# Local attention's probabilities normalised before they are transposed, and a values product that comes out turned, in a fused five-layer kernel on one core

## The chip, the core and the metric

The kernel runs on one core of one Trainium2 chip. The metric is the device time of one execution in microseconds (us), lower is better. Engines are named as in the profile: PE is TensorE (PEld its weight loads), DVE is VectorE, ACT is ScalarE, POOL is GpSimd, SP is the engine that issues most of the transfers.

## What is computed

The input is 2048 tokens of 128 features, all float32. Six stages follow one another, called F S F M U M in the kernel: F is a pair of transformer layers, S a state-space layer, M a mixture of eight experts, U a gated unit. The change lies in the F stages, which run twice, and a little in S. One layer of F is, cut to what matters:

```python
h = shift_token(x)                     # second half of the features comes from the token before
q, k, v = split(h @ wqkv, 3)           # 8 heads of 64
q, k = l2norm(q) * qs, l2norm(k) * ksc
q, k = rotary_xpos(q, k)
sim  = einsum('bhwid,bhwjd->bhwij', 8 * q, look_around(k))   # windows of 64 queries, 128 keys
sim  = where(mask, -big, sim)
attn = softmax(sim)
x = x + einsum('bhwij,bhwjd->bhwid', attn, look_around(v)) @ wo
h = layernorm(shift_token(x)) * lg + lb
a, g = split(h @ w1 + b1, 2)
x = x + (a * gelu(g)) @ w2 + b2
```

S is a layer norm, a linear recurrence over the tokens (written as chunks of 64 tokens, with a scan that carries the state from chunk to chunk) and a product with an output matrix.

## The kernel before, in words

Activations lie feature by token: a tile is 128 features by 512 tokens, a *chunk*, and there are four chunks (NCH). Everything on chip is in one SBUF tensor, `arena`, and one PSUM tensor, `banks`, of eight banks of 512 floats; so the profile's names for operands are always these two, and operations are told apart by their line. The order of the work is written out by hand: each engine has its own in-order program, and semaphores tie them together.

One F stage is a loop over 32 *steps* and eight more for the tail. A step `s` stands for one pair of heads (`hp = s % 4`) of one chunk of one layer (`g = s // 4`, eight groups). Four steps make a *group*. The work on one pair of heads is spread over five steps, so that in each step every engine works on several pairs of heads at different depth:

- step n: PE projects q and k (`project`, L552), ACT squares them (L1004) and copies them out (L999), PE sums the squares (L603), ACT takes the inverse root (L1013, L1016). Transfers turn halves of q and k about (`SWAP`) and spread the inverse norms over partitions (`rstd`); POOL makes the cosine product (L1691 is the sum of cosine and sine parts, L1680 the cosine product).
- step n+1: DVE makes the sine product (`rotate`, L1318), POOL adds (`rotated`).
- step n+2: DVE multiplies by the inverse norms (`normalise`, L1303 and L1304, all operands in SBUF). PE writes the mask into banks 3 and 4 (`masks`, L569) and adds the scores (`scores`, L580): rows are queries, columns keys, four tiles of 128x128 for each of the two heads. DVE takes the row maximum (`maximum`, L1310) and subtracts it on the way to SBUF (`subtract`, L1324). PE transposes the eight tiles back into banks 3 and 4 (`transpose_scores`, L627).
- step n+3: ACT takes the exponential of the transposed scores (`evacuate_scores`, L991, two of 128x512), PE multiplies with the values (`values`, L595): stationary the probabilities, moving 65 columns, 64 of V and one of ones, which gives the row sum. Banks 5 and 6 hold queries by features. DVE takes the reciprocal of the row sums (L1331) and scales (`divide`, L1334).
- step n+4: PE transposes the result to features by tokens (`transpose_out`, L558), ACT copies it out (L1009).

To this each step of a group adds one thing: hp 0 the layer norm ahead of the gated layer (`mlp_norm`; PE L645 and L657, ACT L1044, L1050, L1052, DVE L1380, L1383), hp 1 its first product in three blocks (`hidden`, PE L673 and L680, ACT's GELU L1027, DVE L1343), hp 2 the values' projection for the chunk (`project_v`, PE L620, ACT L1036, DVE's shifted copy L1348 and L1349), hp 3 the second product of the gated layer and the attention's output product (PE L692 and L634, DVE L1369 and L1357). Where an instruction at the head of an engine's queue waits, everything behind it on that engine waits too. The exponential and the GELU need different tables on ACT (ACT_TABLE_LOAD).

Ahead of the 32 steps all four chunks go through the first layer norm (PE L525 and L529, ACT L969, L974, L977, DVE L1291). In S, PE makes 256 small products into banks 4 to 7 (L752), DVE scans them in two pieces of two banks for each half of the partitions (L1447), and PE goes on (L764); POOL makes a table of decays (L1725, L1731) with ACT's exponentials (L958).

The condition under which PE may write the mask of the next pair of heads, and with it everything behind:

```python
after(pe, pt_evac, 2 * n)      # masks: both exponentials of the pair before are out of banks 3 and 4
```

## Time and profile before

| | |
|---|---|
| median of 3 runs | 1258.79 us (1258.54 to 1263.29) |
| the profiled execution, whole | 1265.98 us |
| its span, first to last instruction | 1264.2 us |
| PE busy | 1030.9 us, 82% |
| DVE busy | 739.5 us, 58% |
| ACT busy | 681.2 us, 54% |
| POOL busy | 527.6 us, 42% |
| first F stage | about 19 to 400 us |
| S stage | about 400 to 475 us |
| second F stage | about 475 to 850 us |

Busy time is the union of an engine's instructions. Instructions of one engine overlap at their ends, so a row's duration is a little longer than the distance to the next row; that distance is the time an operation takes from its engine. "[1.40 <-DVE arena L1324]" behind a row says that the engine was idle for 1.40 us before it and what ended the wait.

### The profile page before, as it was taken

To read this page: it belongs to the slowest core of one execution; us is meant where nothing else is said; L and a number is where in the kernel's file an instruction comes from. 1 tells how busy PE (TensorE), PEld (TensorE's weight loads), DVE (VectorE), ACT (ScalarE), POOL (GpSimd) and SP (SyncE) were. 2 spreads that over 40 slices of the span, in tenths; PEclk is the share of its full clock that TensorE was granted. 3 is DMA by queue.
4 is the path that set the end of the run, shared out by engine and by line. 5 is a ranking of instruction groups with operands and counts; after the bars stand their busy time and mean duration, and the time that the engine had idled before them with its cause. 6 is when DMAs were issued, how large, how long until landed. Compare 5 with 4: busy or idle time off the path is not lost. (4 is left out here: it accounts for less than half of the span.)

```text
span 1264.2 us, 25908 instructions
## 1 busy us (share of the span) xinstructions
PE 1030.9 (82%) x9078; PEld 635.6 (50%) x9078; DVE 739.5 (58%) x1625; ACT 681.2 (54%) x1292; POOL 527.6 (42%) x405
## 2 busy tenths in 40 slices
PE   5789999999998686899999999987149976814995
PEld 1445555555553282555555555533139952414885
DVE  2577777767684463777676767753814426571442
ACT  4567667667646615665755766534126635503561
POOL 2675455554422532554444443400645510074441
PEclk9899999999999878999999999998569987956998
DMA  9895334454337002544444443303112230011223
GB/s 337 265 307 117 87 88 99 102 135 98 90 78 100 1 3 63 124 110 92 102 102 102 98 97 89 90 18 150 42 51 65 65 92 0 18 46 51 56 65 117
DMA packets 88943, 120.57 MB, mean 95 GB/s; under 512 B 20368, under 2 KB 72336, under 8 KB 87920
## 3 DMA queue, kind: packets, MB, share of 16 engines
q1 hardware_dynamic: 82256, 96.84, 32.1%
q0 software_dynamic: 6272, 20.44, 4.4%
q8 instruction: 75, 1.23, 0.4%
q10 hardware_dynamic: 288, 1.63, 0.3%
q14 instruction: 52, 0.43, 0.1%
HBM read 63.21 MB, written 22.11 MB: 67 GB/s over the span
## 5 line engine op out<-in xcount | busy, mean ns | idle before, releaser
L1691 POOL TENSOR_TENSOR arena<-arena 128x1024 f32<-128x1024 f32 x64 | 150.9, 2357 | 325.2 <-DVE arena L1318 321.9
L1680 POOL TENSOR_TENSOR arena<-arena 128x1024 f32<-128x1024 f32 x64 | 150.9, 2358 | 51.0 <-ACT arena L999 51.0
L552 PE MATMUL banks<-arena 128*128 128x512 f32 x256 | 126.2, 617 | 14.8 <-ACT arena L999 8.6
L1663 POOL DMA_INDIRECT moe_rows<-arena x64 | 64.8, 1012 | 170.6 <-DVE arena L1516 152.0
L991 ACT ACTIVATE arena<-banks,arena 128x512 f32<-128x512 f32 x128 | 80.8, 681 | 97.0 <-PE banks L627 96.6
L1310 DVE TENSOR_REDUCE arena<-banks 128x4 f32<-128x512 f32 x128 | 82.6, 688 | 79.9 <-PE banks L580 79.2
L1670 POOL DMA_INDIRECT moe_outs<-arena x78 | 81.5, 1045 | 103.6 <-DVE arena L1580 58.4
L1172 ACT ACTIVATE arena<-banks,arena 128x128 f32<-128x128 f32 x312 | 89.0, 369 | 61.9 <-PE banks L843 59.7
L1318 DVE TENSOR_TENSOR arena<-arena 128x1024 f32<-128x1024 f32 x64 | 78.2, 1222 | 25.5 <-DMA arena<-arena 25.3
L1004 ACT ACTIVATE arena<-banks 128x1024 f32<-128x1024 f32 x64 | 65.7, 1026 | 50.3 <-PE banks L552 49.5
L853 PE MATMUL banks<-arena 128*128 x624 | 86.6, 282 | 5.5 <-ACT arena L1172 4.8
L999 ACT ACTIVATE arena<-banks,arena 128x512 f32<-128x512 f32 x128 | 80.7, 686 | 16.9 <-DMA arena<-arena 16.9
L843 PE MATMUL banks<-arena 128*128 128x128 f32 x624 | 86.2, 283 | 2.3 <-ACT arena L1163 2.0
L595 PE MATMUL banks<-arena 128*64 128x65 f32 x2048 | 87.5, 228 | 0.2
L595 PEld LDWEIGHTS banks<-arena 128*64 128x64 f32 x2048 | 70.0, 137 | 33.6 <-issue 33.2
L835 PE MATMUL banks<-arena 128*128 128x128 f32 x78 | 22.6, 290 | 75.8 <-DMA arena<-moe_rows 75.7
L1324 DVE TENSOR_TENSOR arena<-banks,arena 128x512 f32<-128x512 f32 x128 | 82.0, 683 | 0.0
L853 PEld LDWEIGHTS banks<-arena 128*128 128x128 f32 x624 | 76.4, 193 | 10.2 <-issue 9.1
L627 PEld LDWEIGHTS banks<-arena 128*128 128x128 f32 x512 | 59.9, 141 | 42.4 <-issue 31.2
L843 PEld LDWEIGHTS banks<-arena 128*128 128x128 f32 x624 | 79.4, 199 | 2.8 <-ACT arena L1163 2.2
L627 PE MATMUL banks<-arena 128*128 128x128 f32 x512 | 68.4, 275 | 9.4 <-DVE arena L1324 9.4
L580 PE MATMUL banks<-arena 64*64 64x128 f32 x2048 | 71.6, 278 | 5.1 <-DVE arena L1304 4.7
(199 smaller groups left out, 1986.2 us busy)
## 6 DMA issues: line engine op xcount, KB each, us to landing
arena<-arena SPq DMA_DIRECT2D x256, 128.0 KB, 3.8
arena<-rstd SPq DMA_DIRECT2D x128, 256.0 KB, 4.3
moe_rows<-arena POOLq DMA_DIRECT2D x12, 903.0 KB, 7.1
arena<-moe_rows SPq DMA_DIRECT2D x78, 64.5 KB
arena<-in_rot SPq DMA_DIRECT2D x4, 1024.0 KB, 11.5
arena<-in_mw SPq DMA_DIRECT2D x2, 2048.0 KB, 11.3
arena<-moe_outs SPq DMA_DIRECT2D x16, 256.0 KB, 5.1
arena<-ssm_a SPq DMA_DIRECT2D x4, 512.0 KB, 5.8
```

Of the source, the lines that this page charges most:

```text
L552: mm(bank[k], w_qkv[d][:, w0:w0 + P], src, start=True, stop=True).then_inc(proj, 1)
L595: last = mm(bank[5 + e][r0:r0 + WIN, t * VW:(t + 1) * VW], PRT[:, e, w * WIN:(w + 1) * WIN], (VS if w % 2 == 0 else V)[:, t, 2 * hp + e, : ...
L627: last = nc.tensor.transpose(bank[3 + e][:, t * P:(t + 1) * P], PR[:, e, t * P:(t + 1) * P], ident)
L843: last = mm(bank[2 + t % 2][:, j * P:(j + 1) * P], W1E[:, t % 2, j * P:(j + 1) * P], XT[:, t % 2], start=True, stop=True)
L853: last = mm(bank[4 + t % 2][:, 0:DM], GT[:, t % 2, j * P:(j + 1) * P], MW2[:, bass.ds(at * MH + j * DM, DM)], start=(j == 0), stop=(j == M ...
L991: A(PRT[:, e], bank[3 + e][:], ACT.Exp, bias=zero_c).then_inc(pt_evac, 1)
L1172: A(GT[:, t % 2, jj], bank[2 + t % 2][:, jj], ACT.Gelu_apprx_tanh, bias=B1E[:, t % 4, j:j + 1]).then_inc(h_gelu, 1)
L1310: nc.vector.tensor_reduce(mx[:, e], by_row(bank[3 + e][:]), AX.X, ALU.max).then_inc(s_max, 1)
L1324: TT(by_row(PR[:, e]), by_row(bank[3 + e][:]), wide(mx[:, e], P), ALU.subtract).then_inc(s_sub, 1)
L1670: nc.gpsimd.indirect_dma_start(out=outs_dram.ap(), out_offset=bass.IndirectOffsetOnAxis(ap=DST[:, t % 4:t % 4 + 1], axis=0), in_=YO[:, t % ...
L1680: nc.gpsimd.tensor_tensor(TA[:, n % 2], RAW, ROTV[:, :, 0, c * C:(c + 1) * C], ALU.mult).then_inc(cos_done, 1)
L1691: nc.gpsimd.tensor_tensor(TA[:, n % 2], TA[:, n % 2], TB, ALU.add).then_inc(rot_sum, 1)
```

## The change

What it does, in the F stages:

- The maximum is taken negated. ACT reads the scores from PSUM with that as its bias and writes the exponentials to SBUF, untransposed: eight instructions of 128x128 a step (`scores_exp`, L1028 of the new file) for two of 128x512. `subtract` is gone.
- DVE sums the rows of each head (L1380) and takes the reciprocal (L1382). It multiplies the first head's probabilities by it (L1385, 128x512, all in SBUF); POOL does so for the second head (`divide`, L1780).
- One step later PE transposes the normalised probabilities into banks 5 and 6 (L645), DVE copies them to SBUF (`copy_scores`, L1376), and PE multiplies with the values, now stationary (L602): the result comes out as features by tokens in bank 5. ACT copies it to a ring of five buffers (L1047). `transpose_out`, the column of ones and the old `divide` are gone.
- The values' four tiles are copied out of PSUM by ACT and DVE in turn (L1070, L1396), and the carried tile and the shifted copies are made on DVE in five pieces (L1391, L1412, L1413).
- Of the first layer norm only chunk 0 stands ahead of the steps; chunks 1, 2 and 3 are normalised within steps 1, 4 and 5.
- `hidden` of hp 1 is spread over the step: block 0 ahead of `project`, block 1 behind it, block 2 between the two transposes; GELU and gate likewise. The variance product of hp 0 goes to bank 6.

In S the scan is made in eight pieces of one bank, six of ACT's eight decay exponentials go behind its layer norms, and POOL makes all eight products before the eight weighings.

```diff
+                def scores_exp(n, e):
+                    act.wait_ge(s_max, 2 * n + e + 1)
+                    after(act, pt_mm, 2 * (n - 1) + e + 1)
+                    for t in range(TILES):
+                        last = A(PR[:, e, t * P:(t + 1) * P], bank[3 + e][:, t * P:(t + 1) * P], ACT.Exp, bias=mx[:, e, t:t + 1])
+                    last.then_inc(p_exp, 1)
...
+                def copy_scores(n, e):
+                    dve.wait_ge(pt_mm, 2 * n + e + 1)
+                    after(dve, o_mm, n)
+                    nc.vector.tensor_copy(PRT[:, e], bank[5 + e][:]).then_inc(pt_evac, 1)
+
+                def sums(n, e):
+                    dve.wait_ge(p_exp, 2 * n + e + 1)
+                    nc.vector.tensor_reduce(total[:, e], by_row(PR[:, e]), AX.X, ALU.add).then_inc(p_sum, 1)
+                    dve.wait_ge(p_sum, 2 * n + e + 1)
+                    nc.vector.reciprocal(rec[:, e], total[:, e]).then_inc(p_rec, 1)
+                    if e == 0:
+                        dve.wait_ge(p_rec, 3 * n + 1)
+                        TT(by_row(PR[:, 0]), by_row(PR[:, 0]), wide(rec[:, 0], P), ALU.mult).then_inc(p_rec, 1)
...
+            def divide(n):
+                by_row = lambda a: a.rearrange("p (t k) -> p t k", t=TILES)
+                pool.wait_ge(p_rec, 3 * n + 3)
+                nc.gpsimd.tensor_tensor(by_row(PR[:, 1]), by_row(PR[:, 1]), rec[:, 1].unsqueeze(2).to_broadcast([P, TILES, P]),
+                                        ALU.mult).then_inc(p_norm, 1)
...
-                    after(pe, pt_evac, 2 * n)
+                    after(pe, p_exp, 2 * n)
...
+                def values(s, n):
+                    hp, gg = s % HP, 2 * NCH * run + s // HP
+                    pe.wait_ge(pt_evac, 2 * n + 2)
...
+                    for w in range(2 * TILES):
+                        for e in range(2):
+                            last = mm(bank[5][e * DH:(e + 1) * DH, w * WIN:(w + 1) * WIN],
+                                      (VS if w % 2 == 0 else V)[:, w // 2, 2 * hp + e, :], PRT[:, e, w * WIN:(w + 1) * WIN],
+                                      start=True, stop=True)
+                    last.then_inc(o_mm, 1)
...
+                def transpose_scores(s, n, e):
+                    if e == 0:
+                        pe.wait_ge(p_rec, 3 * n + 2)
+                    else:
+                        pe.wait_ge(p_norm, n + 1)
```

Three places where the order moves.

The DVE program in a plain step (hp 3 of a group, up to its own additions), from `normalise` on. Before:

```order
L1303 SCALAR_TENSOR_TENSOR arena<-arena 128x512
L1304 SCALAR_TENSOR_TENSOR arena<-arena 128x512
L1318 TENSOR_TENSOR arena<-arena 128x1024
L1310 TENSOR_REDUCE arena<-banks 128x4 x2
L1324 TENSOR_TENSOR arena<-banks,arena 128x512 x2
L1331 RECIPROCAL arena<-banks 128x4 x2
L1334 TENSOR_TENSOR arena<-banks,arena 128x4x64 x2
```

and with the change (L1356, L1357 `normalise`, L1371 `rotate`, L1376 `copy_scores`, L1363 `maximum`, the rest `sums`):

```order
L1356 SCALAR_TENSOR_TENSOR arena<-arena 128x512
L1357 SCALAR_TENSOR_TENSOR arena<-arena 128x512
L1371 TENSOR_TENSOR arena<-arena 128x1024
L1376 COPY arena<-banks 128x512 x2
L1363 TENSOR_REDUCE arena<-banks 128x4 x2
L1380 TENSOR_REDUCE arena<-arena 128x4
L1382 RECIPROCAL arena<-arena 128x4
L1385 TENSOR_TENSOR arena<-arena 128x512
L1380 TENSOR_REDUCE arena<-arena 128x4
L1382 RECIPROCAL arena<-arena 128x4
```

The two copies stand ahead of the maximum, and three of the five instructions behind it stand where the exponential has to be waited for.

The PE program in step hp 1, from the projection on before, and from the start of the step with the change. Before:

```order
L552 MATMUL banks<-arena 128x512 x2
L558 MATMUL banks<-arena 128x128 x4
L569 MATMUL banks<-arena 64x512 x4
L595 MATMUL banks<-arena 64x65 x8
L603 MATMUL banks<-arena 32x256 x4
L580 MATMUL banks<-arena 64x128 x16
L595 MATMUL banks<-arena 64x65 x8
L673 MATMUL banks<-arena 128x512
L680 MATMUL banks<-arena 128x512
```

and with the change (L689, L692 `hidden`, L568 `project`, L578 `masks`, L645 `transpose_scores`, L589 `scores`, L614 `square_sum`):

```order
L689 MATMUL banks<-arena 128x512
L692 MATMUL banks<-arena 128x512
L568 MATMUL banks<-arena 128x512 x2
L689 MATMUL banks<-arena 128x512
L692 MATMUL banks<-arena 128x512
L578 MATMUL banks<-arena 64x512 x4
L645 MATMUL banks<-arena 128x128 x4
L689 MATMUL banks<-arena 85x512
L692 MATMUL banks<-arena 85x512
L645 MATMUL banks<-arena 128x128 x4
L589 MATMUL banks<-arena 64x128 x16
L614 MATMUL banks<-arena 32x256 x4
```

The gated layer's blocks, which stood behind the attention's work of the step, now stand ahead of and within it.

The DVE program behind the maximum in step hp 2, where the values are copied. Before it held, behind the step's attention work:

```order
L1348 TENSOR_SCALAR arena<-arena 64x2080
L1349 TENSOR_SCALAR arena<-arena 64x1560
```

and with the change (L1391 carry, L1396 values out of PSUM, L1412 and L1413 shifted copies, the others `sums`):

```order
L1391 COPY arena<-arena 64x512
L1380 TENSOR_REDUCE arena<-arena 128x4
L1382 RECIPROCAL arena<-arena 128x4
L1385 TENSOR_TENSOR arena<-arena 128x512
L1396 COPY arena<-banks 128x512
L1412 COPY arena<-arena 64x1024
L1413 COPY arena<-arena 64x1024
L1380 TENSOR_REDUCE arena<-arena 128x4
L1382 RECIPROCAL arena<-arena 128x4
L1396 COPY arena<-banks 128x512
L1412 COPY arena<-arena 64x1024
L1413 COPY arena<-arena 64x512
```

Two copies out of PSUM and the carried tile are new on DVE, and the second head's sums stand behind the first half of them.

## Rows read from the trace of the kernel before

**Rows 1.** Busy time by stretch: us, PE, PEld, DVE, ACT, POOL busy (instructions), PEclk, DMA share, GB/s

```profile
200.00:300.00 100.00, 96.74 (x876) 51.69 (x876) 73.58 (x133) 68.58 (x110) 56.08 (x45) 1.00 0.48 112
```

**Rows 2.** PE timeline, run 0, group from hp 2: start us, us, operation

```profile
207.57 1.88 PE L552 MATMUL banks<-arena 128*128 128x512 f32 x4
209.29 0.60 PE L558 MATMUL banks<-arena 128*128 128x128 f32 x4
209.82 0.41 PE L569 MATMUL banks<-arena 64*64 64x512 bf16 x4
210.16 0.69 PE L595 MATMUL banks<-arena 128*64 128x65 f32 x16
210.78 0.64 PE L603 MATMUL banks<-arena 128*32 128x256 f32 x8
211.35 1.10 PE L580 MATMUL banks<-arena 64*64 64x128 f32 x32
...
213.00 3.86 PE L620 MATMUL banks<-arena 128*128 128x512 f32 x8
216.69 1.04 PE L627 MATMUL banks<-arena 128*128 128x128 f32 x8
217.57 1.88 PE L552 MATMUL banks<-arena 128*128 128x512 f32 x4
...
223.12 2.85 PE L692 MATMUL banks<-arena 128*128 128x512 f32 x6
225.80 3.60 PE L634 MATMUL banks<-arena 128*128 128x512 f32 x8
...
245.04 1.13 PE L673 MATMUL banks<-arena 128*128 128x512 f32 x2
...
252.13 1.88 PE L552 MATMUL banks<-arena 128*128 128x512 f32 x4
```

**Rows 3.** PE timeline, run 1, two plain steps in a row

```profile
524.17 1.25 PE L627 MATMUL banks<-arena 128*128 128x128 f32 x8 [1.40 <-DVE arena L1324]
...
532.16 1.25 PE L627 MATMUL banks<-arena 128*128 128x128 f32 x8 [1.40 <-DVE arena L1324]
```

**Rows 4.** Groups by line on DVE: busy us, mean ns of one, idle before

```profile
L1310 DVE TENSOR_REDUCE arena<-banks 128x4 f32<-128x512 f32 x128 | 82.6, 688 | 79.9 <-PE banks L580 79.2
L1318 DVE TENSOR_TENSOR arena<-arena 128x1024 f32<-128x1024 f32 x64 | 78.2, 1222 | 25.5 <-DMA arena<-arena 25.3
L1348 DVE TENSOR_SCALAR arena<-arena 64x2080 f32<-64x2080 f32 x16 | 19.9, 1242 | 28.4 <-ACT arena L1036 28.4
L1455 DVE COPY arena<-banks 128x512 f32<-128x512 f32 x2 | 1.4, 692 | 3.2 <-PE banks L773 3.2
```

**Rows 5.** ACT timeline: four 128x128 in a row in the M stage

```profile
1195.30 1.14 ACT L1172 ACTIVATE arena<-banks,arena 128x128 f32<-128x128 f32 x4 [2.38 <-PE banks L843]
```

**Rows 6.** Groups by line on ACT

```profile
L1052 ACT ACTIVATE arena<-arena 128x512 f32<-128x512 f32 x16 | 11.6, 723 | 0.5
```

**Rows 7.** Groups by line on POOL

```profile
L1691 POOL TENSOR_TENSOR arena<-arena 128x1024 f32<-128x1024 f32 x64 | 150.9, 2357 | 325.2 <-DVE arena L1318 321.9 <-ACT arena L999 3.3
L1703 POOL TENSOR_TENSOR arena<-arena 128x256 f32<-128x256 f32 x16 | 11.6, 727 | 0.0
```

**Rows 8.** DVE and POOL timelines, where both work in SBUF at once

```profile
38.29 1.32 DVE L1303 SCALAR_TENSOR_TENSOR arena<-arena 128x512 f32<-128x512 f32 x1 [3.96 <-DMA arena<-rstd]
39.53 0.68 DVE L1304 SCALAR_TENSOR_TENSOR arena<-arena 128x512 f32<-128x512 f32 x1
...
36.72 2.35 POOL L1680 TENSOR_TENSOR arena<-arena 128x1024 f32<-128x1024 f32 x1
...
442.88 6.65 DVE L1440 SCALAR_TENSOR_TENSOR arena<-arena 128x512 f32<-128x512 f32 x4
...
443.76 4.55 POOL L1731 TENSOR_TENSOR arena<-arena 64x1024 f32<-64x1024 f32 x2
```

**Rows 9.** PE timeline, the first projection of run 1

```profile
484.81 3.62 PE L552 MATMUL banks<-arena 128*128 128x512 f32 x4 [3.06 <-DVE arena L1291]
```

**Rows 10.** PE timeline, S stage, behind the second scan

```profile
461.51 2.00 PE L764 MATMUL banks<-arena 128*32 128x64 f32 x128 [1.12 <-DVE arena L1447]
```

More of the change, by code:

```diff
@@ L552, in project @@
                         mm(bank[k], w_qkv[d][:, w0:w0 + P], src, start=True, stop=True).then_inc(proj, 1)
-                def transpose_out(s, n, at):
-                    pe.wait_ge(o_norm, 2 * n + 2)
-                    bank7_read(pe, run, at)
-                    for t in range(TILES):
-                        last = nc.tensor.transpose(bank[7][:, t * P:(t + 1) * P], ON[:, n % 2, t], ident)
-                    last.then_inc(ot_mm, 1)
                 def masks(s, n):
@@ L656, in mlp_norm @@
                     pe.wait_ge(mn_sq, gg + 1)
-                    mm(bank[2][:], mean, MSQ, start=True, stop=True).then_inc(mn_var, 1)
+                    mm(bank[6 if s < STEPS else 2][:], mean, MSQ, start=True, stop=True).then_inc(mn_var, 1)
                     if early:
@@ L903, in _ @@
             for k, (kind, norm0, run) in enumerate(plan):
-                cen_bank[0] = 4 * (kind == "F" and run)
                 if kind in "MU":
@@ L1737, in _ @@
                 nc.gpsimd.memset(V, 0.0).then_inc(pool_init, 1)
[L1738 to L1741 removed]
+                for s in range(STEPS + 2):
+                    if 1 <= s <= STEPS:
                         rotated(s - 1, STEPS * run + s - 1)
```

486 lines of the change are left out of this document (267 added, 219 removed).

## The prediction, made before the changed kernel was run

> **What bounds it now.** Busy time by stretch comes first: in a stretch of the first F stage PE is busy 96.7 us of 100 at full clock, no other engine over 74 [rows 1]. Then the PE timeline, row by row; the distance between starts is what an operation takes from PE. In a plain step: project 1.72, transpose_out 0.53, masks 0.34, half the values product 0.62, square sum 0.57, scores 1.03, eight transposes 0.88 (216.69 to 217.57); a group's additions are 3.7 for V, 2.7 for L692, 3.4 for L634, about 0.95 for each of six `hidden` products, about 0.9 for each of the two of the layer norm [rows 2]. One group, from projection to projection of hp 2, takes 252.13 - 207.57 = 44.56 us; in run 1 the same distance is about 44.2, so I use 44.4. Plain steps are bound otherwise: 532.16 - 524.17 = 8.0 us from transposes to transposes, 1.40 of it idle for DVE [rows 3]. The scores-maximum-subtract-transpose chain sets them, not PE's work. So the question is what each engine's program, taken in its order, makes of a group.
>
> **Removed from PE.** 64 steps lose `transpose_out`, 0.53 each: 34 us. The values product keeps its 16 matmuls a step (64 columns for 65): nothing. PE then needs 44.4 less 4 x 0.53 and less the 1.6 or so it now idles in a group: about 40.6. That is the floor.
>
> **Added to DVE.** In a plain step two subtractions (as L1310, 0.60 apart), two reciprocals and two scalings leave, 2.15 us. Two copies out of PSUM come (0.69 each, 0.60 from DVE [rows 4]), two reductions, two reciprocals and a product; with waits on itself I take 1.55 for the first head's sums, 0.85 for the second's. With normalise 1.2, rotate 1.13, maximum 1.2 it is 7.1 us a step. A group adds gate 2.0, layer norm 1.2, residuals 2.9, and for V 4.1: two copies from PSUM 1.2, the carry 0.4, shifted copies 2.5 (L1348 moves 2080 columns in 1.24, so 1024 in some 0.65 [rows 4]). Sum 38.6 us a group: under PE's floor, if nothing waits. ACT's exponential of one head becomes four of 128x128, 1.14 us [rows 5], two heads 2.1 for 1.15: ACT stays near 31 a group. POOL gets a 128x512 product. Between 2.36 for 1024 columns and 0.73 for 256 [rows 7] it is 1.2 (bounds 0.9 and 1.5; the line through both rows gives 1.27).
>
> **The chain through a group.** I lay the programs side by side from PE's `project` in hp 0 (time 0).
> - *Hp 0 and 1.* Project 1.7, centred product 0.9, masks, transposes and square sum 1.8, scores 1.05, and only then the variance, landing at 6.5. Logarithm and exponential (0.7, 0.72 [rows 6]) 8.0, `mlp_norm` 9.3. PE is done at 7.5 and its next instruction is `hidden` block 0: it idles 1.8, where before that product stood at the step's end and was covered. Block 0 1.9, project 1.7, then block 1, whose second half needs gate 0, which on DVE stands behind the sums of hp 0 (done 11.6) and normalise: it starts at 13.9. Masks, transposes, block 2, transposes, scores (landing) 4.8; maximum 0.7, exponential 1.14, inverse norm 0.95, second exponential 1.14, sums 0.9. That is 23.9.
> - *Hp 2 on DVE.* Normalise 1.2, rotate 1.1, copies 1.2, maximum 1.2, carry 0.4, sums 1.5, V copy, two shifts 2.0, sums 0.9, V copy, two shifts 1.8: 11.4 with the gaps.
> - *Hp 3.* Normalise 1.25, rotate 1.1, copies 1.3 (they stand behind rotate, and `values` needs both), values 1.25, L692 2.7, L634 3.4: 11.0.
>
> Sum 46.3 a group, 1.9 over today's, though every engine has room. The work that hid one engine's wait behind another's is now in line with it.
>
> **Waiting for POOL.** L1303, normally 0.69, took 1.32 us: it began at 38.29 while POOL's product ran until 39.07, and the next took 0.68. Four L1440 took 6.65 against POOL's L1731, which itself slowed [rows 8]. DVE's L1310, reading PSUM, shows nothing of it. So an SBUF-only DVE instruction waits for POOL's to end. Today POOL's two 2.36 products start behind rotate and meet DVE's PSUM work. With the change they meet more: POOL's division starts just when the second head's sums end, which is when normalise starts (1.2 in hp 0, of which 0.95 reaches PE, and 1.2 in hp 1); the first head's product in hp 2 meets the cosine product (1.45), the carry the end of the sum (0.3), the last shifts the division (0.6). Together 4.5 a group.
> The Trainium skill ("SBUF — State Buffer", Who interferes with whom) says that an instruction of VectorE with two SBUF inputs, and copies in the two-port mode, share a port pair with GpSimd under an exclusive lock, held for the whole instruction, and that a reduction does not. The rows agree for L1303. By its rule all of the above would wait in full, 50.8 a group; without any such wait it would be 46.3.
> Ends are 0 and 4.5; since some waits fall where DVE would have waited anyway I take four fifths: 49.9 a group, 5.5 over 44.4. There are six such groups in each of two runs, steps 8 to 31: **+66**.
>
> **Early steps, 3 to 7 of each run.** Now 43.8. A plain step becomes DVE's 7.1 plus 0.6 waiting for the exponential, 7.7; a chunk of the first norm adds about 1.6 to steps 4 and 5; the V step 11.5, the one with L634 9.9: 48.0, +4. With full waits for POOL 57.3, +13.5. Four fifths of the way, both runs: **+23**.
>
> **First layer norm.** In run 1 project starts at 484.81 [rows 9] behind four chunks; chunk 0 alone (products, square, root, shifted write on the same durations) is ready at 478.8: -6. In run 0 the start is gated by the first transfers as well (L1318 idles for DMA in [rows 4]); between 0 and -5 I take -3. **-9**.
>
> **S stage.** PE waits 1.12 for the second scan and starts late for it [rows 10]: -2 with single-bank scans. Norms free of decay exponentials may give 3 more, base sums among them and POOL's later weighings may take it back: -1, bounds -5 and +3. **-3**. The tail steps lose a transpose and gain sums: 0, hidden by the MLP's chain. M and U are unchanged.
>
> **Sum.** The profiled execution took 1265.98, the median is 1258.79, 7 less. 1266 + 66 + 23 - 9 - 3 = 1343; against the median's runs **1336 us**.
>
> **Rivals.**
> - *The chain holds, the waits for POOL mostly don't* (DVE reaches the port first, POOL gives way, and POOL has time). For it: L1304 and L1318 show no loss in the mean [rows 4]. Against it: both sides of the meeting lost in [rows 8]. 12 x 1.9 + 8 - 9 - 3 = +19: 1285, 1278 as a median; 1255 to 1300 with its bounds.
> - *Faster: PE stays the bound.* The mechanism is the room the sums show: DVE 38.6 and ACT 31 under PE's 40.6, with exponentials, copies and V running a step ahead so that `masks`, `hidden` and `values` find their inputs ready. For it: today's group has the same depth and idles only 1.6. It decides if DVE leads PE by over 3 us at the end of hp 1. 12 x (40.6 - 44.4) = -46, early -5, -9, -3: 1203, 1196 as a median; any mixture up to 1250. Against it: `residual` ties all three engines once a group, so a lead cannot last over it.
> - *PE's clock.* With 10 us of idle in each group it could fall to the lower level, as the four passes of L552 did, 3.62 for 1.88, behind the idle ahead of [rows 9]. In plain steps with 1.40 idle in 8.0, L627 takes 1.25 for 1.04 [rows 2, 3] and the projections behind stay at 1.88. A fourth of PE's work at half clock is +10 a group, half hidden: +60, near 1396.
>
> **Chances.** Chain with POOL waits 0.56, chain alone 0.23, PE bound 0.15, clock 0.06. A measurement here tells 0.5% (6 us) from no change. All of the first and fourth lie above that, of the second three quarters; the faster case and an eighth of the second lie below. Slower 0.79, rounded down to 0.76 because a chain laid by hand errs on the long side; same 0.06, faster 0.18. The range reaches from 1248, which takes in the chain alone and leaves out most of the PE-bound case, to 1366, where every wait is paid and the division costs 1.5.
>
> **What would show it.** PE busy in a stretch of F down from 97 of 100 to near 80, at full clock; DVE near 80. A group near 50 us from projection to projection. PE idle about 1.8 ahead of the first `hidden` block, by DVE's `mlp_norm`; idle ahead of masks by ACT's exponentials; idle ahead of values by DVE's copies. Normalise at 1.2 or more in the mean for 0.69 today. The first projection of run 1 some 6 us behind S. I am wrong if a group takes under 44, if PE's waits ahead of `hidden` are absent, or if normalise stays near 0.7, in which case the chain alone is left.

## The result, and the profile after

The changed kernel takes **1391.43 us** (median of 4 runs, 1383.65 to 1397.02) beside 1260.84 us for the kernel before in the same session (1258.54 to 1263.29): a ratio of 1.103, 95% interval 1.097 to 1.109. The forecast of 1336 had the direction and not the size, and the result lies above its range (1248 to 1366). The profiled execution took 1391.31 us, its span 1389.5 us.

Busy time of the whole, from the page of the changed kernel:

```profile
PE 1046.2 (75%) x8822; PEld 612.0 (44%) x8822; DVE 942.1 (68%) x1773; ACT 704.1 (51%) x1628; POOL 625.8 (45%) x467
```

DVE is busy for 203 us more than before (the time in which its instructions wait for POOL is in that), PE for 15. The stretches that answer to [rows 1] (us, then busy time of PE, PEld, DVE, ACT and POOL, granted clock, DMA share, GB/s), one in each run of F:

```profile
200.00:300.00 100.00, 81.30 (x771) 41.76 (x770) 86.40 (x129) 60.42 (x132) 61.17 (x48) 0.98 0.37 82
800.00:900.00 100.00, 85.52 (x776) 42.98 (x777) 86.74 (x128) 58.35 (x131) 49.80 (x31) 0.97 0.38 86
```

PE is down from 96.74 of 100 to 81.30, DVE up from 73.58 to 86.40, and neither is full. Where PE's work set a group's length in the kernel before, waits from engine to engine set it in this one. One group of run 1 on PE (start us, us, operation, idle ahead of it and what ended that), to be read against [rows 2]; it starts in hp 0:

```profile
734.05 1.88 PE L568 MATMUL banks<-arena 128*128 128x512 f32 x4
735.76 1.06 PE L661 MATMUL banks<-arena 128*128 128x512 f32 x2
...
743.84 1.12 PE L689 MATMUL banks<-arena 128*128 128x512 f32 x2 [1.76 <-DVE arena L1447]
...
748.98 1.12 PE L692 MATMUL banks<-arena 128*128 128x512 f32 x2 [0.58 <-DVE arena L1405]
...
758.15 0.41 PE L578 MATMUL banks<-arena 64*64 64x512 bf16 x4 [0.36 <-ACT arena L1028]
...
760.68 0.66 PE L645 MATMUL banks<-arena 128*128 128x128 f32 x4 [0.49 <-POOL arena L1780]
761.27 1.10 PE L589 MATMUL banks<-arena 64*64 64x128 f32 x32
763.56 1.15 PE L602 MATMUL banks<-arena 128*64 128x64 f32 x32 [1.19 <-DVE arena L1376]
764.64 3.00 PE L628 MATMUL banks<-arena 128*128 128x512 f32 x6
769.65 1.37 PE L628 MATMUL banks<-arena 128*128 128x512 f32 x2 [2.01 <-DVE arena L1396]
770.82 3.38 PE L568 MATMUL banks<-arena 128*128 128x512 f32 x4
```

L568 is the projection, L689 `hidden`, L578 masks, L645 transposes, L602 values, L628 the V projection. The idle time stands where the forecast put it: 1.76 ahead of the first `hidden` block by `mlp_norm` (forecast 1.8), masks held by ACT's exponentials, values by DVE's copies. What it did not have are the last two rows: 2.01 of idle time ahead of the fourth V product, and a projection behind it that takes 3.38 for the 1.88 of [rows 2]. Most of its four products ran at the lower of the clock's two levels: the granted clock is 0.50 from 771 to 773 us and 1.00 before the break (764 to 768). All six groups of run 1 show such a break with a slowed product or projection behind it. In run 0 the same break is there, and behind three of its five the projection keeps its 1.88:

```profile
197.72 1.13 PE L628 MATMUL banks<-arena 128*128 128x512 f32 x2 [2.01 <-DVE arena L1396]
198.68 1.88 PE L568 MATMUL banks<-arena 128*128 128x512 f32 x4
```

DVE and POOL in the group shown above:

```profile
746.13 0.69 DVE L1356 SCALAR_TENSOR_TENSOR arena<-arena 128x512 f32<-128x512 f32 x1
746.74 1.53 DVE L1357 SCALAR_TENSOR_TENSOR arena<-arena 128x512 f32<-128x512 f32 x1
...
763.43 1.27 DVE L1363 TENSOR_REDUCE arena<-banks 128x4 f32<-128x512 f32 x2
764.76 2.58 DVE L1391 COPY arena<-arena 64x512 f32<-64x512 f32 x1
```

```profile
746.22 1.50 POOL L1780 TENSOR_TENSOR arena<-arena 128x512 f32<-128x512 f32 x1 [3.36 <-DVE arena L1382]
...
762.39 2.35 POOL L1775 TENSOR_TENSOR arena<-arena 128x1024 f32<-128x1024 f32 x1 [1.67 <-DVE arena L1371]
764.71 2.35 POOL L1764 TENSOR_TENSOR arena<-arena 128x1024 f32<-128x1024 f32 x1
```

The second half of normalise (L1357) begins while POOL divides (L1780, 746.22 to 747.72) and ends after it: 1.53 for 0.69. The carry (L1391), 0.42 when alone, takes 2.58 because POOL's cosine product started 0.05 earlier. POOL's division loses too where DVE has begun first: 1.50 here, with L1356 0.09 ahead of it, and 1.04 where it begins first.

Where the 125.3 us between the two spans (1264.2 and 1389.5) lie, by the starts of the projections (step 0, 3, 8, 31), of S and of the second F:

| stretch | before | after | difference | forecast |
|---|---|---|---|---|
| start to step 0, run 0 / run 1 | 19.3 / 11.8 | 14.3 / 5.9 | -10.9 | -9 |
| steps 0 to 3, run 0 / run 1 | 27.4 / 24.6 | 34.2 / 25.6 | +7.8 | no term |
| steps 3 to 8, run 0 / run 1 | 49.9 / 43.8 | 59.4 / 58.1 | +23.7 | +23 |
| steps 8 to 31, run 0 | 255.6 | 305.8 | +50.2 | +33 |
| steps 8 to 31, run 1 | 252.9 | 292.7 | +39.8 | +33 |
| step 31 to S's first product, run 0 | 33.5 | 44.9 | +11.4 | 0 |
| step 31 to the first product of M, run 1 | 64.3 | 73.9 | +9.6 | 0 |
| S | 87.3 | 83.7 | -3.6 | -3 |
| M, U, M | 393.8 | 391.1 | -2.7 | 0 |

A group takes 51.1 us in run 1 for 44.2, and 52.6 to 53.4 in run 0 (one of 56.4) for about 44.6.

### The profile page after: what moved, and what is told of

The parts are those of the page before. It is cut to its first block and busy times, and to the rows that moved or that the text cites. A ratio compares the mean times of both kernels' runs of the same rounds, so it can differ in the third digit from the quotient of the medians.

```text
span 1389.5 us, 25981 instructions
## 1 busy us (share of the span) xinstructions
PE 1046.2 (75%) x8822; PEld 612.0 (44%) x8822; DVE 942.1 (68%) x1773; ACT 704.1 (51%) x1628; POOL 625.8 (45%) x467
## 5 line engine op out<-in xcount | busy, mean ns | idle before, releaser
L1028 ACT ACTIVATE arena<-banks,arena 128x128 f32<-128x128 f32 x512 | 141.5, 377 | 89.5 <-DVE arena L1363 89.5
L1780 POOL TENSOR_TENSOR arena<-arena 128x512 f32<-128x512 f32 x64 | 76.9, 1201 | 238.8 <-DVE arena L1382 238.8
L568 PE MATMUL banks<-arena 128*128 128x512 f32 x256 | 139.8, 673 | 15.0 <-ACT arena L1037 9.1
L1224 ACT ACTIVATE arena<-banks,arena 128x128 f32<-128x128 f32 x312 | 89.0, 369 | 59.0 <-PE banks L868 58.8
L1380 DVE TENSOR_REDUCE arena<-arena 128x4 f32<-128x512 f32 x128 | 87.6, 684 | 23.1 <-ACT arena L1028 22.0
L602 PE MATMUL banks<-arena 128*64 128x64 f32 x2048 | 78.0, 232 | 33.2 <-DVE arena L1376 32.9
L645 PE MATMUL banks<-arena 128*128 128x128 f32 x512 | 85.1, 290 | 19.2 <-POOL arena L1780 11.0
L1371 DVE TENSOR_TENSOR arena<-arena 128x1024 f32<-128x1024 f32 x64 | 80.4, 1256 | 26.8 <-DMA arena<-arena 26.6
L602 PEld LDWEIGHTS banks<-arena 128*64 128x64 f32 x2048 | 68.9, 144 | 61.1 <-DVE arena L1376 48.0
L628 PE MATMUL banks<-arena 128*128 128x512 f32 x128 | 71.1, 673 | 30.0 <-DVE arena L1396 30.0
L1037 ACT ACTIVATE arena<-banks,arena 128x512 f32<-128x512 f32 x128 | 81.3, 697 | 19.6 <-DMA arena<-arena 19.6
L1376 DVE COPY arena<-banks 128x512 f32<-128x512 f32 x128 | 84.3, 685 | 5.4 <-PE banks L645 4.0
L568 PEld LDWEIGHTS banks<-arena 128*128 128x128 f32 x256 | 52.2, 212 | 80.1 <-issue 70.5
L868 PE MATMUL banks<-arena 128*128 128x128 f32 x624 | 86.3, 283 | 0.0
L1363 DVE TENSOR_REDUCE arena<-banks 128x4 f32<-128x512 f32 x128 | 82.1, 683 | 5.2 <-PE banks L589 5.0
L645 PEld LDWEIGHTS banks<-arena 128*128 128x128 f32 x512 | 56.5, 143 | 63.1 <-issue 34.9
```

What stands on the lines that cost most here:

```text
L568: mm(bank[k], w_qkv[d][:, w0:w0 + P], src, start=True, stop=True).then_inc(proj, 1)
L602: last = mm(bank[5][e * DH:(e + 1) * DH, w * WIN:(w + 1) * WIN], (VS if w % 2 == 0 else V)[:, w // 2, 2 * hp + e, :], PRT[:, e, w * WIN:(w ...
L645: last = nc.tensor.transpose(bank[5 + e][:, t * P:(t + 1) * P], PR[:, e, t * P:(t + 1) * P], ident)
L868: last = mm(bank[2 + t % 2][:, j * P:(j + 1) * P], W1E[:, t % 2, j * P:(j + 1) * P], XT[:, t % 2], start=True, stop=True)
L1028: last = A(PR[:, e, t * P:(t + 1) * P], bank[3 + e][:, t * P:(t + 1) * P], ACT.Exp, bias=mx[:, e, t:t + 1])
L1224: A(GT[:, t % 2, jj], bank[2 + t % 2][:, jj], ACT.Gelu_apprx_tanh, bias=B1E[:, t % 4, j:j + 1]).then_inc(h_gelu, 1)
```

## The experiments

Groups are given as in run 1 unless said otherwise; "less" is against 1391.43.

**The division of the second head left out** (e1_nodiv).

```diff
-                        pe.wait_ge(p_norm, n + 1)
+                        pe.wait_ge(p_rec, 3 * n + 3)
...
-                    if s >= 2:
-                        divide(STEPS * run + s - 2)
```

> The changed kernel with the second head's division on POOL left out (those probabilities stay unnormalised); the transposes of that head wait for the reciprocal instead. Theory A (chain plus waits of SBUF-only DVE work for POOL's): in a group the division held L1357 for 1.53 instead of 0.68 us in hp 0 and hp 1, a shift for 0.35, and PE's second transposes for about 0.5. A group falls by about 2, from 51.1 to 49, and the kernel by 30 to 40 us, to about 1355. Theory B (the order of the chain alone, POOL's presence costs nothing): only the 0.5 of hp 2 goes, 5 to 10 us, about 1383.

1343.69 us, ratio 1.068 (1.061 to 1.074): 48 less. L1357 is back at 684 ns in the mean for 1029, a group at 49.05, a group of run 0 near 49.9, and the tails give 3.8 and 2.7. The whole is more than the 30 to 40 us expected, and it is more than L1357's loss: PE's 11.0 us of waiting for the division are gone as well. The run leaves the second head unnormalised.

**The carry on ScalarE** (e2_carry).

```diff
-                    if hp == 2 and g < 2 * NCH:
-                        carry_v(g, gg)
...
+                    if t == 0:
+                        A(VS[WIN:P, 0], V[WIN:P, TILES - 1], ACT.Copy).then_inc(v_carry, 1)
```

> The changed kernel with the carried values tile copied by ACT (as before the change) instead of DVE. Theory A: L1391 took 2.58 us on DVE for a copy worth 0.43, because it began just behind POOL's cosine product. With it go about 2 us in each V step, PE's 2.0 of idle ahead of the fourth V product and the half-clock projection behind it (3.4 for 1.9); ACT pays 0.6. The first head's product then may wait for POOL in its place, up to 0.9. 16 groups times 1.5 to 3: 25 to 45 us less, about 1355. Theory B: the copy takes its 0.4 us wherever it stands, and ACT's 0.6 delays the second exponential: within 10 us of 1391.

1376.67 us, 1.091 (1.084 to 1.098): 15 less, under what theory A gave and above its rival. Group 49.7. Nearly all of it is in run 1 (steps 8 to 31: 283.7 for 292.7). Run 0 keeps its length (305.4 for 305.8), though the carry took 2.57 there too; no run tells why. Part of the meeting moves on to the first head's product, which takes 1041 ns in the mean for 895.

**GpSimd's rotary products on 64 of 512 columns** (e3_poollight).

```diff
+                w = C if n < 2 else 64
-                nc.gpsimd.tensor_tensor(TA[:, n % 2], RAW, ROTV[:, :, 0, c * C:(c + 1) * C], ALU.mult).then_inc(cos_done, 1)
+                nc.gpsimd.tensor_tensor(TA[:, n % 2, :, 0:w], RAW[:, :, 0:w], ROTV[:, :, 0, c * C:c * C + w], ALU.mult).then_inc(cos_done, 1)
```

> The changed kernel with POOL's two rotary products of a step done on 64 of 512 columns (the rest of q and k stays stale), so that POOL is nearly free; every dependency stays. Theory A: all waits of DVE for POOL but the division's go: the carry 2.1, the first head's product in hp 3 0.7. A group falls from 51.1 to about 48, plus the clock of one projection (1.5): 45 to 70 us less, 1320 to 1345. Theory B: nothing waits for POOL's products by dependency in the steady steps, so within 15 us of 1391.

1366.92 us, 1.085 (1.079 to 1.091): 25 less, where theory A gave 45 to 70. The carry takes 483 ns in the mean, the four V products run without a break and the projection behind them at 1.88. L1357 stays at 1029, since the division, left as it was, still meets it. Most of q and k is stale in this run.

**Both divisions on VectorE** (e4_bothdve).

```diff
+                    else:
+                        dve.wait_ge(p_rec, 3 * n + 3)
+                        TT(by_row(PR[:, 1]), by_row(PR[:, 1]), wide(rec[:, 1], P), ALU.mult).then_inc(p_norm, 1)
...
-                        divide(STEPS * run + s - 2)
```

> The changed kernel with both heads' divisions on DVE. Theory A: DVE gets 0.65 us in each of 64 steps, 42 us in all, but L1357 loses its 0.85 in two of four steps and PE no longer waits for POOL: the two nearly cancel, 1380 to 1405. Theory B (DVE's sum of work counts, POOL's presence doesn't): 40 us more, about 1432.

1385.19 us, 1.098 (1.092 to 1.105), group 51.1 as before: within the noise of the changed kernel's 1.103. In the whole trace DVE's second product costs 45.1 us, and normalise and rotate (L1356, L1357, L1371) take 32.7 less; PE's 11.0 of waiting for GpSimd's division are gone. So the division on GpSimd gained the kernel nothing that these runs can tell.

**`hidden` and the gate at the end of the step again** (e5_hidden; PE's, ScalarE's and VectorE's parts alike).

```diff
-                    if gating:
-                        hidden(g - 2, s, 0)
                     if s < STEPS:
                         project(s, n)
...
                         values(s - 3, n - 3)
+                    if gating:
+                        for j in range(3):
+                            hidden(g - 2, s, j)
```

> The three blocks of `hidden`, the three exponentials of the gate and its VectorE part stand together at the end of hp 1's step again, as before the change. Theory A (part of a group's loss is PE idling for `mlp_norm` ahead of the first `hidden` block, 1.76 us, and for gate 0 ahead of the second, which later work used to cover): that idle goes, PE waits 0.3 to 1 us from block to block instead, a group gets 1.5 to 3 us shorter (48 to 49.6 for 51.1), the whole 25 to 50 us (1341 to 1366). Rival B (a group is bound by the chain scores, exponentials, sums, division, transposes, and the place of the MLP's blocks only moves idle time about): within 8 us of 1391, idle ahead of the transposes grows by what is saved ahead of `hidden`.

1410.11 us, 1.117 (1.110 to 1.125): 19 more, and both theories are wrong. The 1.76 us are gone, and between the first block and the second PE now waits 2.23 where 0.3 to 1 was expected. ScalarE's timeline has the reason (hp 1 of run 1; L1062 is the GELU):

```profile
711.76 0.65 ACT L1044 ACTIVATE arena<-banks 128x512 f32<-128x512 f32 x1
712.42 1.28 ACT L1062 ACT_TABLE_LOAD   x1
713.72 0.69 ACT L1062 ACTIVATE arena<-banks,arena 128x512 f32<-128x512 f32 x1
```

```profile
711.21 1.02 PE L694 MATMUL banks<-arena 128*128 128x512 f32 x2
714.46 1.70 PE L691 MATMUL banks<-arena 128*128 128x512 f32 x2 [2.23 <-ACT arena L1062]
```

The product of block 1 needs the bank that block 0's GELU reads, and that GELU stands behind the exponentials and a load of its table. Spread out, that load (745.04 to 746.32 in the changed kernel) runs beside block 0 and the projection. In run 1 the old place makes a group 2.6 to 4.2 us longer (53.7 to 55.3 for 51.1). PE's waits ahead of values and for the division grew too, by 5.8 and 6.6 us over the trace, and no run takes the sum apart.

**VectorE's copies ahead of `rotate`** (e6_copyfirst).

```diff
+                    if not gating and 0 <= s - 3 < STEPS:
+                        copy_scores(n - 3, 0)
+                        copy_scores(n - 3, 1)
                     if 0 <= s - 1 < STEPS:
                         rotate(s - 1, n - 1)
```

> In all steps but hp 1 of the MLP's, VectorE copies the transposed probabilities out of PSUM ahead of `rotate` instead of behind it. Theory A (the values product waits 1.2 us in hp 2 and 0.3 in hp 3 for these copies, and that wait is in line with the chain): 0.5 to 1.5 us a group less, 10 to 25 us in all (1366 to 1381). Rival B (the next scores product depends on `rotate` by way of POOL's sum, so that delaying it gives the time back): within 5 us of 1391 or slower.

1433.07 us, 1.138 (1.131 to 1.145): 42 more. PE's idle time ahead of values is gone (33.2 us in the whole trace to 3.6), as meant, and that ahead of `hidden` grew from 34.7 to 58.1. The rows in hp 0 say why (L1447 is the second half of `mlp_norm`, L1767 here the cosine product):

```profile
714.06 0.69 DVE L1444 TENSOR_TENSOR arena<-banks,arena 128x512 f32<-128x512 f32 x1 [0.55 <-ACT arena L1087]
714.79 2.55 DVE L1447 TENSOR_SCALAR arena<-arena 128x512 f32<-128x512 f32 x1
```

```profile
712.40 2.36 POOL L1778 TENSOR_TENSOR arena<-arena 128x1024 f32<-128x1024 f32 x1 [6.74 <-DVE arena L1371]
714.70 2.35 POOL L1767 TENSOR_TENSOR arena<-arena 128x1024 f32<-128x1024 f32 x1
```

With `rotate` later POOL's two products start later, and the second begins 0.09 ahead of L1447, which takes 2.55 us for 0.55. A meeting with POOL had been avoided in the changed kernel (L1447 takes 0.55 in all its 16 places there) and is made here in 12 of 16; PE idles 3.77 for 1.76. It is not the only one: the first head's product is slowed in more places too, while the carry is slowed in fewer. Changed kernel, then this run:

```profile
L1385 DVE TENSOR_TENSOR arena<-arena 128x512 f32<-128x512 f32 x64 | 57.3, 895 | 2.2
L1391 DVE COPY arena<-arena 64x512 f32<-64x512 f32 x16 | 36.2, 2262 | 1.7 <-PE banks L602 0.9
```

```profile
L1385 DVE TENSOR_TENSOR arena<-arena 128x512 f32<-128x512 f32 x64 | 92.7, 1449 | 2.2
L1391 DVE COPY arena<-arena 64x512 f32<-64x512 f32 x16 | 22.1, 1382 | 1.3 <-PE banks L602 0.9
```

Rival B's path, the scores made later by way of `rotate` and POOL's sum, does not show: PE's idle time ahead of them is 11.8 us for 13.1.

**No sums and no division at all** (e7_nonorm; the probabilities go on as exponentials).

```diff
-                        pe.wait_ge(p_rec, 3 * n + 2)
+                        pe.wait_ge(p_exp, 2 * n + 1)
...
-                    if 0 <= s - 2 < STEPS:
-                        sums(n - 2, 0)
```

> Neither head's sums nor divisions are made: the transposes take the exponentials as they are, and the output is not normalised at all. It leaves the turned values product, the four exponentials of 128 columns and the order of everything else. Theory A (normalising ahead of the transposes, on DVE and POOL together, is what lengthened steps; what the order costs by itself is small): a group near 46 us, early steps and tails shorter too, 1290 to 1310. Rival B (the order of the MLP's parts and the copies ahead of values cost as much by themselves): a group at 48 to 49, 1330 to 1350.

1287.24 us, 1.019 (1.010 to 1.027): 104 less, 3 beyond theory A's range and far from rival B's. Most groups of run 1 take 45.1, two take 47; run 0's take 46.0 to 47.8. The turned product and the new order, without any normalising, are still no faster than the kernel before (30 us more than the 1257.67 beside it).

**The kernel before, with S's part of the change alone** (b1_ssm).

```diff
-                for z in range(2):
-                    dve.wait_ge(state_mm, 2 * z + 2)
+                for z in range(4):
+                    dve.wait_ge(state_mm, z + 1)
```

> The kernel of before with the S stage's part of the change alone: the scan in eight pieces of one PSUM bank, the bias added between the norms, the decay exponentials and the weighings in the new order. The term of the prediction was -3 us (bounds -5 and +3); in the profile of the change S took 3.6 us less. Expected 1256 to 1258 for 1260, all of it between the first product of S and the last; rival: within 1 us of before, the gain in S of the changed kernel then comes from something else, such as a shorter last MLP chain.

1259.49 us (10 runs) beside 1257.67 (13 runs): ratio 1.000 (0.996 to 1.003). S is 3.8 us shorter in its profile (83.5 for 87.3), as in the changed kernel, so the term is right by the trace; 3.8 us are 0.3%, and the runs can't tell them from nothing.

**Every meeting with GpSimd short or gone** (e8_shortpool: the carry and the rotary products as in the two runs above, and the division on one block of four).

```diff
-                nc.gpsimd.tensor_tensor(by_row(PR[:, 1]), by_row(PR[:, 1]), rec[:, 1].unsqueeze(2).to_broadcast([P, TILES, P]),
+                nc.gpsimd.tensor_tensor(by_row(PR[:, 1])[:, 0:1], by_row(PR[:, 1])[:, 0:1], rec[:, 1, 0:1].unsqueeze(2).to_broadcast([P, 1, P]),
```

> Carry on ScalarE, GpSimd's rotary products on 64 of 512 columns from the third on, and its division on one block of 128 columns of four: every GpSimd instruction that met a VectorE one is short or gone, the order of both engines' programs stays. Left out: the rotation of most columns and three quarters of the second head's division. Theory A (the prediction's two terms: a chain of 46.3 us by itself, and waits for GpSimd that were paid in full, 4.8): a group at 46 to 47.5 us, 1310 to 1330 in all. Rival B (the three remedies tried singly overlap, -2.0, -1.4 and -2 us a group each for the same idle time): a group at 48 to 49, 1340 to 1355.

1339.39 us, 1.061 (1.055 to 1.066): between the two theories. The group is theory A's, 47.4 in every one of run 1; run 0's groups stay at 50.5 to 53.1, which neither had. In the stretch from 200 to 300 us the granted clock is 0.93 here, from 700 to 800 it is 1.00 (0.98 and 0.97 in the changed kernel), so part of what run 0 keeps is clock. In run 1 the chain is 47.4 with GpSimd nearly out of the way, 3.7 under 51.1. That is not all meetings of two engines: the projection is back at full clock, PE's wait for the division falls from 11.0 us to 2.6 over the trace, the carry's 0.4 has left VectorE, and L1357 (L1359 here) still stands at 807 ns.

**The division on ScalarE** (e9_actdiv; nothing left out, the carry on ScalarE as well).

```diff
+                    for t in range(TILES):
+                        last = A(PR[:, 1, t * P:(t + 1) * P], PR[:, 1, t * P:(t + 1) * P], ACT.Copy, scale=rec[:, 1, t:t + 1])
```

> The second head's division stands on ScalarE, as four copies of 128 columns with a scale each, behind the squares of the step after; the carry stands on ScalarE too. Nothing is left out. GpSimd is left with its rotary products. Theory A (what the division costs is its place on GpSimd, by the shared wait with VectorE and by its latency): as with the division left out, less the carry's 1.4: a group at 48 to 49 us, 1335 to 1355. Rival B (ScalarE then waits for VectorE's sums at the start of each step, and its copies for GpSimd come 1.1 us later, which the next scores product pays): 1370 or more.

1348.71 us, 1.068 (1.062 to 1.073), group 48.7: theory A. ScalarE pays 82 us of busy time for it, and PE's wait for the division, 11.0 us by POOL in the changed kernel, is 29.5 by ScalarE; against that PE's waits fall from 30.0 to 12.2 ahead of the V products, from 33.2 to 23.0 ahead of values and from 13.1 to 3.8 ahead of the scores.

**The same, with the sums taken by the exponentials** (e10_accum).

```diff
-                        last = A(PR[:, e, t * P:(t + 1) * P], bank[3 + e][:, t * P:(t + 1) * P], ACT.Exp, bias=mx[:, e, t:t + 1])
+                        last = A(PR[:, e, t * P:(t + 1) * P], bank[3 + e][:, t * P:(t + 1) * P], ACT.Exp, bias=mx[:, e, t:t + 1],
+                                 accum_out=total[:, e, t:t + 1])
...
-                    nc.vector.tensor_reduce(total[:, e], by_row(PR[:, e]), AX.X, ALU.add).then_inc(p_sum, 1)
```

> As the kernel with the division on ScalarE, and the row sums are taken by the exponentials themselves (each instruction of 128 columns adds its row up on the way), so that VectorE loses two reductions in every step. Theory A (VectorE's sums, two of about 0.65 us in a step, stand in the chain of each step): close to the kernel without any normalising, 1295 to 1320, a group at 46.5 to 47.5. Rival B (that kernel's gain of 104 us came from the transposes not waiting for VectorE at all, and reciprocals and a product still in line keep most of the wait): 1325 or more.

1344.28 us, 1.065 (1.059 to 1.070): rival B. In the stretch from 200 to 300 us DVE is busy 71.9 for 81.7 of the run above and ScalarE 78.0 for 71.7. The 4 us between the two medians lie within the noise of the runs; a group of run 1 takes 48.0 for 48.7.

**The sums by the exponentials, and nothing else** (e11_accumonly; the edit just shown, on the changed kernel itself).

> The kernel of the change with that one alteration: the exponentials add up their rows, and the reductions are gone from VectorE; the division stays on GpSimd, the carry on VectorE. Theory A (the reductions are in line): 0.65 us a step at least, 64 steps, 42 us or more less: 1335 to 1355. Rival B (GpSimd's share decides and shorter sums only bring its division forward onto other VectorE work): 1365 to 1390.

1359.00 us, 1.076 (1.071 to 1.081): 32 less, group 49.3, between the two. With the division on GpSimd the shorter sums help, with it on ScalarE (the run above) they do not clearly: the two repairs overlap. Here the division comes early enough that PE no longer waits for it (11.0 us in the changed kernel), while L1357 stays at 1017 ns.

**The tap products ahead of the division on GpSimd** (e12_tapsfirst). In run 0 of the changed kernel POOL's timeline shows two products of 256 columns behind the division:

```profile
239.52 1.04 POOL L1780 TENSOR_TENSOR arena<-arena 128x512 f32<-128x512 f32 x1 [4.29 <-DVE arena L1382]
240.51 1.07 POOL L1788 TENSOR_TENSOR arena<-arena 128x256 f32<-128x256 f32 x1
241.54 1.17 POOL L1793 TENSOR_TENSOR arena<-arena 128x256 f32<-128x256 f32 x1
```

and VectorE, which there has normalise and rotate, 1.44, 1.10 and 1.74 for 0.69, 0.69 and 1.21:

```profile
239.66 1.44 DVE L1356 SCALAR_TENSOR_TENSOR arena<-arena 128x512 f32<-128x512 f32 x1
241.03 1.10 DVE L1357 SCALAR_TENSOR_TENSOR arena<-arena 128x512 f32<-128x512 f32 x1
242.05 1.74 DVE L1371 TENSOR_TENSOR arena<-arena 128x1024 f32<-128x1024 f32 x1
```

```diff
-                    if s >= 2:
-                        divide(STEPS * run + s - 2)
                     if run == 0:
                         taps_products(s - KTB)
+                    if s >= 2:
+                        divide(STEPS * run + s - 2)
```

> In run 0 GpSimd makes its two tap products of 256 columns ahead of the division, right behind the cosine product, where it sits idle for 4 us, and not behind the division, where they run beside VectorE's normalise and rotate. Run 1 has no taps and is untouched. Theory A (run 0's groups are 2.3 us longer than run 1's because the division pushed the tap products onto VectorE's two-input instructions): run 0's groups fall from 53.4 to 51.1 to 52, 8 to 15 us in all (1376 to 1383). Rival B (the extra is VectorE's and ScalarE's own share of the taps, 0.42 and 0.55 a step, now in line): within 4 us of 1391.

1381.74 us, 1.095 (1.090 to 1.101): 10 less, theory A in the time. Run 0's groups fall to 51.8 to 52.7 and not to run 1's 51.1, so part of their extra has another cause; steps 8 to 31 go from 305.8 to 297.2. Run 1 keeps 51.1.

**The first layer norm ahead of step 0 again** (e13_lnahead).

```diff
-        LN_CEN, LN_VAR = (4, 7, 7, 7), (5, 6, 6, 6)
-        LN_STEP = {1: 1, 4: 2, 5: 3}
+        LN_CEN, LN_VAR = (4, 5, 6, 7), (2, 3, 2, 3)
+        LN_STEP = {}
```

> The first layer norm's four chunks stand ahead of the first projection again, in banks 2 to 7, and none in steps 1, 4 and 5; nothing else of the change is undone. It prices the prediction's term of -9 together with the chunks' cost inside the early steps. Theory A (the chunks cost in steps 1, 4 and 5 what VectorE and ScalarE spend on them, 1.6 us each, since those steps are bound by their chain): the start gets 5 to 6 us longer in each run and the first eight steps 3 to 6 shorter, the whole within 6 us of 1391. Rival B (in the early steps the chunks also hold banks and delay transposes, most of the early steps' +31 us): 10 us or more faster, 1380 or less.

1391.65 us, 1.104 (1.101 to 1.108): no difference, theory A. Start to step 0 gets 7.8 and 6.7 us longer, steps 0 to 8 get 6.2 and 3.4 shorter. So of the 14.5 us that the start gains by this comparison 5 are left after eight steps; the rest goes back inside them. In run 0 3.3 of the 6.2 lie in steps 0 to 3, where the change puts a chunk into step 1.

## Why the forecast was wrong in size, point by point

The terms sum to 77 us, and the spans differ by 125.3. Of the 48 that are missing, 24 are in the groups (90.0 for 66, of it 17 in run 0), 21 in the tails, which the forecast put at 0, and 8 in steps 0 to 3, for which it had no term; the other stretches together came out 5 better. So two steps of it failed: the tails "hidden by the MLP's chain", and "six such groups in each of two runs", which took run 0 for a copy of run 1. What the runs showed in their place follows.

**What bounds the kernel, and the sign.** Right. PE is no longer the bound, DVE and the order took over; the waits that the forecast named are in the timeline, that for `mlp_norm` with the size named.

**A group: 49.9 forecast, 51.1 in run 1.** The forecast had a chain of 46.3 and four fifths of 4.5 for GpSimd, 3.6. The run with every meeting short gives 47.4 and 3.7, so the chain laid by hand was about 1.1 too short, 7 us of a run's six groups. That "four fifths" of 4.5 came near 3.7 is luck, since the 3.7 are not made up as forecast. The carry was put down at 0.3 of waiting, when it waits for the whole of the next product, 2.1; behind it the V products break off, and in run 1 the projection that follows the break of 2.01 runs mostly at the lower clock, 1.5 us more in the group shown. Removing this one meeting gave 1.4 a group in run 1 and nothing in run 0. The remark on PE's clock was a rival with 0.06 and "+10 a group"; it took part after all, about once in a group of run 1, not as a case of its own.

**Run 0's groups: 33 forecast, 50.2 measured.** Failed: the step "six such groups in each of two runs". Run 0's POOL also has tap products, and its DVE their sums. The division was inserted ahead of them and pushed them from their place right behind the cosine product onto normalise and rotate. That is 8.6 us by the run that puts them back, of the 10.4 by which run 0's stretch grew more than run 1's. In the forecast the division itself was the only thing that GpSimd's list had gained; what stood behind it was not looked at.

**Early steps, 3 to 7: 23 forecast, 23.7 measured.** Right in the sum, and by luck: 11.6 were forecast for each run, and run 1 has 14.2, run 0 9.4. Both were reckoned from the 43.8 of run 1; run 0 took 49.9 before. In run 1 the steps take 58.05, near the 57.3 that the forecast gave for full waits; without normalising they take 48.5, near its chain of 48.0.

**Steps 0 to 3: no term, +7.8 measured.** 6.8 of it is in run 0, and 3.3 of those are the chunk of the first norm in step 1 by the run that moves it back. "About 1.6" for a chunk was counted in steps 4 and 5 alone; for three chunks the two runs give 6.2 and 3.4.

**Start and S: -9 and -3 forecast, -10.9 and -3.6 measured.** Right in the traces: run 1's start -5.9 for -6, run 0's -5.0 for -3, and S -3.8 in the run with S's part alone. Runs of the whole can't tell either from nothing: the times of the two runs made for them did not move. The run that moves the first norm back makes the starts 14.5 longer, not 10.9, since with four chunks ahead the changed kernel starts later than the kernel before (22.1 for 19.3 in run 0).

**Tails: 0 forecast, +21 measured.** Failed: the step "The tail steps lose a transpose and gain sums: 0, hidden by the MLP's chain". At the end of run 0:

```profile
452.87 1.07 PE L645 MATMUL banks<-arena 128*128 128x128 f32 x4 [2.37 <-DVE arena L1385]
454.80 1.11 PE L645 MATMUL banks<-arena 128*128 128x128 f32 x4 [0.86 <-POOL arena L1780]
456.70 1.98 PE L602 MATMUL banks<-arena 128*64 128x64 f32 x32 [0.79 <-DVE arena L1376]
```

The last pair of heads goes through exponential, sum, reciprocal, product, transposes, copy and values with nothing left on PE to lie beside it: 4.0 us of idle time in three rows. Before, the row sum came with the values and the division was followed by one transpose. Without normalising the two tails take 38.5 and 69.6 us, 6.4 and 4.2 shorter, so about half of the 21 is normalising in line (leaving out the second head's division alone gives 6.5); no run of these tells what the other half is.

**The rivals.** The chain without GpSimd's waits (1278) fell with the rows of L1357 and L1391. The Trainium skill ("SBUF — State Buffer", Who interferes with whom) has VectorE's two-input instructions on SBUF and its copies and tensor_scalar in two-port mode share a locked port pair with GpSimd, and reductions stay outside of it. The traces agree in each case: 1.53 for 0.69 (two inputs), 2.58 for 0.42 (copy), 2.55 for 0.55 (tensor_scalar, with the copies ahead of `rotate`), and 684 ns in the mean for 128 reductions (L1380), 685 with GpSimd's products short. By its rule in full the forecast's group would have been 50.8, nearer to 51.1 than the 49.9 of four fifths, though the parts of the 4.5 were off there as well. PE as the bound (1196) never came near: even without normalising a group stays above 44.2.

Left open: the other half of the tails, why the carry's removal gave nothing in run 0, why one group of run 0 takes 56.4, and why the changed order without normalising still costs 30 us (13 to 34 by the interval). The traces show where PE's idle time is in that run, ahead of the first `hidden` products and ahead of values, but no run tells what it is worth. The kernel before (L673 `hidden`, L595 values), then the run without normalising (L689, L602):

```profile
L673 PE MATMUL banks<-arena 128*128 128x512 f32 (+1 forms) x96 | 55.5, 661 | 8.6 <-DVE arena L1383 5.0 <-ACT arena L1027 3.6
L595 PE MATMUL banks<-arena 128*64 128x65 f32 x2048 | 87.5, 228 | 0.2
```

```profile
L689 PE MATMUL banks<-arena 128*128 128x512 f32 (+1 forms) x96 | 58.6, 695 | 35.7 <-DVE arena L1447 32.3 <-ACT arena L1065 3.4
L602 PE MATMUL banks<-arena 128*64 128x64 f32 x2048 | 77.0, 230 | 24.3 <-DVE arena L1376 24.0
```

No version that I ran beats the kernel before; S's part alone equals it.

## What to carry to other kernels

When work leaves the bounding engine, lay out the chain that each step then has, and count in the first steps and the tail as well; in the tail little lies beside it. Before an instruction goes onto an idle GpSimd, look at which VectorE instructions run at that time with both inputs in SBUF, or as an SBUF copy or tensor_scalar, and at what stands behind the new instruction in GpSimd's list: both can cost more than the work saved. A wait named in the trace is not by itself a gain to be had. Two that were taken away here, ahead of `hidden` and ahead of values, made the kernel 19 and 42 us slower.

## What the runs showed of the hardware that was not expected

A VectorE copy of 64x512 that starts 0.05 us behind a GpSimd product of 1024 columns takes 2.58 us, 0.42 alone; a tensor_scalar of 128x512 that starts 0.09 behind takes 2.55 for 0.55. What is lost is about the rest of GpSimd's instruction, so who begins first decides. In the first V step of run 0 the same carry is 0.38 ahead of the product; it takes 0.70, and the product 2.53 for 2.35:

```profile
43.47 0.70 DVE L1391 COPY arena<-arena 64x512 f32<-64x512 f32 x1
```

```profile
43.85 2.53 POOL L1764 TENSOR_TENSOR arena<-arena 128x1024 f32<-128x1024 f32 x1
```

GpSimd's division loses as well when VectorE has begun 0.09 ahead, 1.50 for 1.04.

The exponential on ScalarE can add up its 128 columns. It is not free: behind each of the 512 exponentials the trace has a second instruction (ACTIVATION_READ_ACCUMULATOR, 211 ns in the mean), and ScalarE is busy 751.2 us for 704.1. The kernel with nothing else altered was still 32 us faster than the changed one.

Behind the break of 2.01 us at 767.6 PE's projection took 3.38 us; behind a break of the same length at 195.7 it took 1.88. With the carry on ScalarE or the rotary products short the break is 0.5 or absent, and no such slow projection is left in the groups.
